# A gated-graph, attention kernel on one core: the last group's third stream in other banks and buffers, and a written order for the last passes

## The chip, the core and the metric

One core of a Trainium2 chip runs the whole program. The metric is device time in microseconds (us). Three runs of the kernel before took 1487.03 to 1487.71, median 1487.14.

## What is computed

The reference takes `x` (128 graphs of 64 nodes, 256 features, float32) and one 64x64 adjacency `adj`, and applies four graph layers, each followed by a residual and a layer norm. Cut to what matters:

```python
x = layernorm(x + L0(x, adj))   # three gated (GRU) steps: neighbour sum, z and r gates, tanh
x = layernorm(x + L1(x, adj))   # q k^T masked by adj, divided by its row norm, times v
x = layernorm(x + L2(x, adj))   # 8-head attention masked by adj, projection, o + layernorm(o)
x = layernorm(x + L3(x, adj))   # logits s1_i + s2_j, leaky relu, softmax; elu(att @ h + beta * h)
```

## The kernel before

The 128 graphs are cut into 16 groups of 512 rows (4 tiles of 128 tokens, two graphs in a tile). Each group passes through three streams of named chunks. Stream A is L0 and its norm (`turn_x`, `neighbours`, `gate_u` to `gate_v`, `update`, `turn_h`, `stats_x`, `normalise_x`). Stream B is L1, and L2 up to the attention output (`turn_y`, `products_t`, `relate`, `mix1`, `product_q/k/v`, `scores`, `softmax`, `turn_probs`, `attend`, `divide`). Stream C, the third, is the projection of L2, its norms, and L3 (`turn_c`, `project`, `residual2`, `products_s`, `products_s2`, `logits3`, `products_h`, `softmax3`, `turn_att`, `mix3`, `elu`). In one pass of the loop A works on group g+3 or g+2, B on g+2 or g+1, C on g+1 or g, so that three groups are in work at once. Groups are numbered 0 to 15 here; A, B and C of group 15 are the last work of the program.

The order is written out by hand. `ORDER` gives each chunk four phases, one for each of TensorE (PE), ScalarE (ACT), VectorE (DVE) and GpSimd (POOL); `run` sorts by the engine's phase modulo 1000, and the thousands say how many passes later the chunk runs. Every engine has its own queue in that order, and semaphores (`Signal`, counted by group) tie the engines together: an instruction that waits holds up all that stands behind it on its engine. The first passes and the last three, in which groups 13 to 15 run out, are the same table without the loop.

PSUM is split by stream: `psA` (2 banks) for A, `psB` (4) for B, `psC` (2) for C. So C of a group starts in `turn_c` only when C of the group before has read `psC` for the last time; PE waits for that in

```python
if n == 0 and not first(g):
    pe.wait_ge(elu_ready.s, elu_ready.at(g - 1, 2))
```

Stream C's buffers are `cTh`, `cTl` (the transposed input, split into a high and a low float32r part), `y3`, `y4`, `pre`, `h3`. A product with weights runs three times (high-high, high-low, low-high), in `parts3` (512 columns) or `token3` (256 columns); both record all their instructions on one line (L500, L515). Transposes of `turn` are L617.

In the last group, `spin_last` puts products on PE whose result in `psA` nobody reads: 28 ahead of the second `turn_y`, 7 and 40 ahead of the two `turn_c`, 6, 11, 5, 13, 5 and 10 elsewhere, 125 in all (L523). `spin_first` does so in group 0.

Of the kernel before, what the change touches and what calls it, by code (L numbers as in the profile page):

```python
# [14 lines left out]

# [11 lines left out]
P = 128  # L27
# [45 lines left out]
]  # L73

# [11 lines left out]
def gnn_kernel(nc, x, adj, w3, w3_b, u3, u3_b, w4, w4_b, w5, w5_b, u5, u5_b, Wq, Wk, Wv,  # L86
# [14 lines left out]
    with ExitStack() as ctx:  # L101
# [166 lines left out]

        def run(x, chunks, i):
            for stream, name, n, phase in sorted(ORDER, key=lambda entry: entry[3][x] % 1000):  # L270
                g = i + {"P": 3, "A": 3, "B": 2, "C": 1}[stream] - phase[x] // 1000
                if stream == "P" and not first(g):
                    continue
                if name in chunks and not (isinstance(g, int) and not 0 <= g < GROUPS):
                    chunks[name](g, n)

        def whole_program(eng, x, chunks):
# [4 lines left out]
            for i in range(GROUPS - 3, GROUPS):  # L282
                run(x, chunks, i)
# [7 lines left out]
        def _(sp):  # L291
# [47 lines left out]
        def _(pool):  # L339
# [65 lines left out]
            def project(g, n):  # L405
                for k in range(2):
# [17 lines left out]
        def _(pe):  # L424
# [196 lines left out]
            def turn_y(g, n):  # L621
                if n == 0 and not first(g):
                    pe.wait_ge(o_ready.s, o_ready.at(g - 1, T))
                if n == 1:
                    pe.wait_ge(norm2_copied.s, norm2_copied.at(g, 2))
                    spin_last(g, 28)
# [80 lines left out]
            def scores(g, n):  # L707
# [3 lines left out]
                if n == 0:  # L711
                    spin_last(g, 6)
# [13 lines left out]
            def turn_probs(g, n):  # L726

                for r in range(R):
                    spin_last(g, (11, 0, 5, 0)[r])
# [18 lines left out]
            def project(g, n):  # L748
                spin_last(g, 13)
                for t in range(T):  # L750
                    last = token3(tok(psC)[:, t, :], t, cTh, cTl, wph, wpl, slice(0, D), splitC(g, 0))
# [16 lines left out]

            def products_h(g, n):
                pe.wait_ge(e_added.s, e_added.at(g, 1))  # L770
                for t in range(T):
                    last = token3(tok(psC)[:, t, :], t, cTh, cTl, w3gh, w3gl, slice(0, D), splitC(g, 1))
                    if t % 2 == 1:
                        last.then_inc(h3_ready.s, 1)

            def turn_att(g, n):
                spin_last(g, 10)
                pe.wait_ge(att_ready.s, att_ready.at(g, 2))
                pe.wait_ge(h3_copied.s, h3_copied.at(g, 1))
                for t in range(T):  # L780
                    last = nc.tensor.transpose(psC[:, 0, t * P:(t + 1) * P], att_bd[:, t, :], ident[:, :])
                last.then_inc(attT_ready.s, 1)

            def mix3(g, n):
                pe.wait_ge(h3_copied.s, h3_copied.at(g, 2))
                pe.wait_ge(attT_copied.s, attT_copied.at(g, 1))
                for t in range(T):
                    last = nc.tensor.matmul(tok(psC)[:, t, :], attT[:, t, :], h3[:, t, :], start=True, stop=True)  # L788
# [12 lines left out]
        def _(act):  # L801
# [113 lines left out]
            def normalise(g, n):  # L915
                norm(g, n, 2, pre, (None, y3, y4)[n])
# [6 lines left out]
            def turn_c(g, n):  # L923
                for f in range(H):
                    act.wait_ge(cT_ready.s, cT_ready.at(g, n * H + f + 1))
                    nc.scalar.copy(cTh[:, f, :], psC[:, f, :]).then_inc(cTh_ready.s, 1)
# [77 lines left out]
        def _(dve):  # L1004
# [128 lines left out]
            def stats(g, n):  # L1133
                norm(g, n, 2, *((y3, o2_ready, 2), (pre, pre3_ready, 1), (pre, pre4_ready, 2))[n])
# [6 lines left out]
            def turn_c(g, n):  # L1141
                for f in range(H):
                    dve.wait_ge(cTh_ready.s, cTh_ready.at(g, n * H + f + 1))
                    TT(cTl[:, f, :], psC[:, f, :], f32(cTh[:, f, :]), ALU.subtract).then_inc(cTl_ready.s, 1)
# [50 lines left out]
            def project(g, n):  # L1195
                for k in range(2):
                    dve.wait_ge(proj_ready.s, proj_ready.at(g, k + 1))
                    TT(y3[:, 2 * k:2 * k + 2, :], tok(psC)[:, 2 * k:2 * k + 2, :],
                       bproj_bc[:, :].unsqueeze(1).to_broadcast([P, 2, D]), ALU.add).then_inc(o2_ready.s, 1)

            def residual2(g, n):
                if not first(g):
# [92 lines left out]
```

## Time and profile before

| | us |
|---|---|
| median of 3 runs (range) | 1487.14 (1487.03 to 1487.71) |
| the profiled execution, its own time | 1486.91 |
| its span | 1484.6 |
| PE busy in the span | 1434.5 (97%) |
| DVE busy | 1112.1 (75%) |
| ACT busy | 907.3 (61%) |
| POOL busy | 382.6 (26%) |

A timeline row reads: start, duration, engine, line, operation, output <- input, shape, count, and in brackets the engine's idle time before it and who ended it. A row of the chain of waits reads: start, duration, engine, output, line, count. Each row's duration of a matmul holds its pipeline's drain; the distance of two starts is what it costs in a series. PEclk is the clock granted to PE, 1.00 for 2.4 GHz and 0.50 for 1.2 GHz.

### The profile page before, as it was taken

What the parts mean: (1) busy time and instruction counts of PE and PEld (TensorE: products, weight loads), DVE (VectorE), ACT (ScalarE), POOL (GpSimd) and SP (SyncE); (2) the same over time, 40 slices, a digit from 0 to 9 for tenths busy, and PEclk for the clock granted to TensorE, in tenths of its full rate; (3) what the DMA queues carried; (4) which work ended last, traced back from release to release, by engine and by line L of the source; (5) the groups of instructions that cost most, each with busy time, mean ns of one, the idle gap of its engine ahead of it and who ended that gap; (6) DMA issues with size and microseconds to landing.
All of it is one profiled execution on the core that took longest, in us unless ns stands there. A gap on an engine that the chain in (4) does not pass through costs nothing.

```text
span 1484.6 us, 30667 instructions
## 1 busy us (share of the span) xinstructions
PE 1434.5 (97%) x11788; PEld 1233.5 (83%) x11788; DVE 1112.1 (75%) x2694; ACT 907.3 (61%) x1648; POOL 382.6 (26%) x367
## 2 busy tenths in 40 slices
PE   7999999999999999999999999999999999999885
PEld 6778788888888888888888888888888888888774
DVE  4555678778787877878787787878778787877665
ACT  4555566666666666666666666666666666666442
POOL 4111211404231240423124042312304231230312
PEclk9999999999999999999999999999999999999898
DMA  4010100001010000101000000100000010000000
GB/s 168 1 29 1 29 2 15 30 4 41 1 42 0 14 28 6 36 0 42 0 14 28 13 29 0 42 0 14 28 14 28 0 42 0 14 14 1 15 2 28
DMA packets 29339, 30.43 MB, mean 20 GB/s; under 512 B 1808, under 2 KB 28176, under 8 KB 29296
## 3 DMA queue, kind: packets, MB, share of 16 engines
q1 hardware_dynamic: 28672, 29.43, 6.2%
q8 instruction: 30, 0.49, 0.1%
q0 software_dynamic: 624, 0.40, 0.1%
q14 instruction: 13, 0.11, 0.0%
HBM read 21.44 MB, written 8.39 MB: 20 GB/s over the span
## 4 chain that ended last, share of the span: by engine, by line
PE 86%; DVE 7%; ACT 3%; issue 2%; POOL 1%; DMA 0%; DVEq 0%; SPq 0%; ACTq 0%; POOLq 0%
PE psA L500 45%; PE psB L500 9%; PE psC L515 6%; PE psB L515 6%; PE psA L555 4%; PE psA L607 3%; PE psC L788 2%; PE psB L676 2%; PE psB L617 2%; PE psB L732 2%; ACT vbd L963 1%; DVE h_tok L1106 1%; PE psC L617 1%; DVE al L1071 1%; PE psB L661 1%
## 5 line engine op out<-in xcount | busy, mean ns | idle before, releaser
L373 POOL TENSOR_TENSOR hl<-tr,hh 128x512 fp32r<-128x512 f32 x96 | 122.6, 1298 | 426.1 <-ACT hh L873 426.1
L861 ACT COPY tz<-psA 128x512 f32<-128x512 f32 x96 | 56.5, 588 | 122.7 <-PE psA L500 122.7
L1076 DVE SCALAR_TENSOR_TENSOR tr<-tr,h 128x512 f32<-128x512 f32 x96 | 76.2, 804 | 55.9 <-ACT tr L869 55.8
L869 ACT ACTIVATE tr<-psA,bias_r 128x512 f32<-128x512 f32 x96 | 66.1, 689 | 70.6 <-PE psA L500 70.6
L1071 DVE TENSOR_TENSOR al<-psA,ah 128x512 fp32r<-128x512 f32 x96 | 62.1, 685 | 57.9 <-ACT ah L856 57.9
L884 ACT ACTIVATE th<-psA,bias_h 128x512 f32<-128x512 f32 x96 | 66.1, 689 | 57.6 <-PE psA L500 57.5
L1063 DVE TENSOR_TENSOR hl<-h,hh 128x512 fp32r<-128x512 f32 x96 | 63.3, 688 | 44.2 <-ACT hh L851 42.8
L1082 DVE TENSOR_TENSOR tz<-psA,tz 128x512 f32<-128x512 f32 x96 | 66.3, 690 | 32.4 <-PE psA L500 32.4
L500 PE MATMUL psA<-hh,u3h 128*128 128x512 f32 x192 | 80.1, 417 | 5.5 <-DVE al L1071 5.5
L380 POOL TENSOR_TENSOR ln_rsA<-ln_veA,minus_half 128x4 f32<-128x4 f32 x16 | 20.0, 1249 | 251.7 <-DVE ln_nmA L1124 251.7
L1088 DVE TENSOR_TENSOR th<-th,h 128x512 f32<-128x512 f32 x96 | 65.9, 686 | 20.4 <-ACT th L884 20.4
L500 PE MATMUL psA<-hh,u5h 128*128 128x512 f32 x192 | 78.5, 409 | 0.0
L902 ACT ACTIVATE y<-pre,ln_nbC,ln_rsC 128x256 f32<-128x256 f32 x128 | 66.6, 596 | 18.7 <-POOL ln_nbC L384 18.7
L500 PE MATMUL psA<-ah,w5h 128*128 128x512 f32 x192 | 76.4, 398 | 0.0
L500 PE MATMUL psA<-hl,u5h 128*128 128x512 f32 x192 | 75.7, 394 | 0.0
L500 PE MATMUL psA<-hh,u5l 128*128 128x512 f32 x192 | 75.4, 393 | 0.0
L500 PE MATMUL psA<-al,w5h 128*128 128x512 f32 x192 | 75.4, 393 | 0.0
L500 PE MATMUL psA<-hl,u3h 128*128 128x512 f32 x192 | 75.3, 392 | 0.0
L500 PE MATMUL psA<-ah,w4h 128*128 128x512 f32 x192 | 75.3, 392 | 0.0
L500 PE MATMUL psA<-ah,w3h 128*128 128x512 f32 x192 | 75.3, 392 | 0.0
L500 PE MATMUL psA<-al,w3h 128*128 128x512 f32 x192 | 75.3, 392 | 0.0
L500 PE MATMUL psA<-al,w4h 128*128 128x512 f32 x192 | 75.2, 392 | 0.0
(235 smaller groups left out, 4586.5 us busy)
## 6 DMA issues: line engine op xcount, KB each, us to landing
x_in<-in_x_dram SPq DMA_DIRECT2D x16, 512.0 KB, 4.2
x_res<-in_x_dram SPq DMA_DIRECT2D x16, 512.0 KB, 3.5
out_dram<-y SPq DMA_DIRECT2D x16, 512.0 KB, 3.1
probs<-in_L_gnn_w_w_dram SPq DMA_DIRECT2D x2, 512.0 KB, 6.2
y<-in_L_gnn_w_qkv_dram SPq DMA_DIRECT2D x2, 384.0 KB, 10.2
probsT<-in_L_gnn_u_w_dram SPq DMA_DIRECT2D x2, 256.0 KB, 6.6
probsT<-in_L_gnn_w_w_dram SPq DMA_DIRECT2D x1, 512.0 KB, 7.4
pre<-in_L_gnn_Wv_dram SPq DMA_DIRECT2D x1, 256.0 KB, 7.9
```

The costliest lines, as they stand in the source:

```text
L373: nc.gpsimd.tensor_tensor(rhl[:, f, :], rh[:, f, :], rhh[:, f, :].bitcast(F32), ALU.subtract).then_inc(rhl_ready.s, 1)
L500: last = nc.tensor.matmul(out, w_[:, c, cols], x_[:, c, :], start=start and n == 0, stop=stop and n == 3 * H - 1, skip_group_check=reopened)
L515: last = nc.tensor.matmul(out, x_[:, c, rows], w_[:, c, cols], start=n == 0, stop=n == 3 * H - 1)
L555: last = nc.tensor.matmul(psA[:, f, t * P:(t + 1) * P], src[:, t, f * P:(f + 1) * P], adjT_bd[:, :], start=True, stop=True)
L869: nc.scalar.activation(tr[:, f, :], psA[:, f, :], ACT.Tanh, bias=bias_r[:, f:f + 1], scale=0.5).then_inc(tr_ready.s, 1)
L884: nc.scalar.activation(th[:, f, :], psA[:, f, :], ACT.Tanh, bias=bias_h[:, f:f + 1]).then_inc(th_ready.s, 1)
L902: nc.scalar.activation(dst[:, t, :], src[:, t, :], ACT.Identity, bias=ln_nb[s][:, t:t + 1], scale=ln_rs[s][:, t:t + 1]).then_inc(ln_out[s] ...
L1063: TT(hl[:, f, :], h[:, f, :], f32(hh[:, f, :]), ALU.subtract).then_inc(hl_ready.s, 1)
L1071: TT(al[:, f, :], psA[:, f, :], f32(ah[:, f, :]), ALU.subtract).then_inc(al_ready.s, 1)
L1076: nc.vector.scalar_tensor_tensor(out=rh[:, f, :], in0=tr[:, f, :], scalar=1.0, in1=h[:, f, :], op0=ALU.add, op1=ALU.mult).then_inc(rh_read ...
L1082: TT(tz[:, f, :], psA[:, f, :], tz[:, f, :], ALU.add).then_inc(zsum_ready.s, 1)
L1088: TT(th[:, f, :], th[:, f, :], h[:, f, :], ALU.subtract).then_inc(d_ready.s, 1)
```

## The change

C of group 15 works in other memory: its PSUM is `psA`, its buffers are those of stream A (`ah`, `al`, `x_in`, `tr`, `x_res`, `tz`), which A no longer needs by then. `third(g)` chooses. Its `turn_c` drops the wait for `elu_ready` of group 14. Only the spread of one logit vector over the columns (now `spread_s`, 8 small products) still writes `psC`, and carries that wait; in group 15 it stands after the first half of `products_h`, the exponential of the logits stands ahead of the copies of `h3`, and two of the four pairs of `dots` after `cTl`. The last three passes no longer use `ORDER`: a table `TAIL` gives each chunk of groups 13 to 15 a place on each engine. The products of `spin_last` are gone; those of group 0 stay.

```diff
+TAIL = [
+    ("gate_r", 1, 0, (0, 0, 0, 2)), ("neighbours", 2, 0, (0, 3, 0, 0)), ("gate_u", 2, 0, (1, 5, 0, 0)),
...
+Third = namedtuple("Third", "ps th tl y3 y4 pre h3")
...
+        def third(g):
+            if last_group(g):
+                return Third(psA, ah, al, x_in, tokens(tr), x_res, tokens(tz))
+            return Third(psC, cTh, cTl, y3, y4, pre, h3)
...
-            for i in range(GROUPS - 3, GROUPS):
-                run(x, chunks, i)
+            for name, n, back, place in sorted(TAIL, key=lambda entry: entry[3][x]):
+                if place[x]:
+                    chunks[name](GROUPS - 1 - back, n)
...
-            def spin_last(g, k):
-                if isinstance(g, int) and g == GROUPS - 1:
-                    pe.wait_ge(pre1_ready.s, pre1_ready.at(g, 2))
-                    spin(psA[:, 0, :], k)
...
             def turn_c(g, n):
-                spin_last(g, (7, 40)[n])
-                if n == 0 and not first(g):
+                c = third(g)
+                if n == 0 and not first(g) and not last_group(g):
                     pe.wait_ge(elu_ready.s, elu_ready.at(g - 1, 2))
-                turn(g, n, (o_tok, y3)[n], (o_ready, ln_out[2])[n], 0, psC, cT_ready)
+                turn(g, n, (o_tok, c.y3)[n], (o_ready, ln_out[2])[n], 0, c.ps, cT_ready)
...
-            def products_s2(g, n):
-
-                spin_last(g, 5)
+            def spread_s(g):
+
                 pe.wait_ge(s_ready.s, s_ready.at(g, 2 * T))
-                pe.wait_ge(cTl_ready.s, cTl_ready.at(g, 2 * H))
+                if last_group(g):
+                    pe.wait_ge(elu_ready.s, elu_ready.at(g - 1, 2))
+                else:
+                    pe.wait_ge(cTl_ready.s, cTl_ready.at(g, 2 * H))
...
             def products_h(g, n):
-                pe.wait_ge(e_added.s, e_added.at(g, 1))
-                for t in range(T):
-                    last = token3(tok(psC)[:, t, :], t, cTh, cTl, w3gh, w3gl, slice(0, D), splitC(g, 1))
+                c = third(g)
+                if not last_group(g):
+                    pe.wait_ge(e_added.s, e_added.at(g, 1))
+                for t in range(T):
+                    last = token3(tok(c.ps)[:, t, :], t, c.th, c.tl, w3gh, w3gl, slice(0, D), splitC(g, 1))
                     if t % 2 == 1:
                         last.then_inc(h3_ready.s, 1)
+                    if t == 1 and last_group(g):
+                        spread_s(g)
...
+            def exp3(g):
+                act.wait_ge(e_shift.s, e_shift.at(g, 1))
+                nc.scalar.activation(e3[:, :, :], e3[:, :, :], ACT.Exp).then_inc(e_exp.s, 1)
+
             def products_h(g, n):
+                c = third(g)
+                if last_group(g):
+                    exp3(g)
...
+                if n == 1 and last_group(g):
+                    dots(g, range(2, T))
...
             def residual2(g, n):
-                if not first(g):
+                c = third(g)
+                if not first(g) and not last_group(g):
                     dve.wait_ge(stored.s, stored.at(g - 1, 16))
```

The first place where the order moves is PE between L1's and L2's products of group 15. `ones_col` rows end `mix1`; `w3h` rows are unread products; `y2` is the input of L2; `y3` and `s_tok` are group 14's, of stream C. Before:

```order
L685 MATMUL psB<-ones_col,rel 64x1 [waits relsq_ready]
L685 MATMUL psB<-ones_col,rel 64x1 x7
L523 MATMUL psA<-w3h 128x512 [waits pre1_ready,norm2_copied]
L523 MATMUL psA<-w3h 128x512 x27
L617 MATMUL psB<-ident,y2 128x128 [waits y2_ready] x4
L617 MATMUL psB<-ident,y2 128x128 x4
L500 MATMUL psB<-yTh,qkvh 128x512 [waits yTh_ready]
```

and with the change:

```order
L731 MATMUL psB<-ones_col,rel 64x1 [waits relsq_ready]
L731 MATMUL psB<-ones_col,rel 64x1 x7
L664 MATMUL psC<-ident,y3 128x128 [waits y34_ready] x4
L664 MATMUL psC<-ident,y3 128x128 x4
L664 MATMUL psB<-ident,y2 128x128 [waits y2_ready,norm2_copied]
L664 MATMUL psB<-ident,y2 128x128 [waits y2_ready] x3
L664 MATMUL psB<-ident,y2 128x128 x4
L810 MATMUL psC<-ident,s_tok 64x64 [waits s_ready,cTl_ready]
L810 MATMUL psC<-ident,s_tok 64x64 x7
L555 MATMUL psB<-yTh,qkvh 128x512 [waits yTh_ready]
```

The 28 unread products went; 8 transposes of group 14 came ahead of `y2`, and 8 small products of group 14 ahead of `product_q`.

The second place is DVE from the softmax of group 15's attention (`probs`, `smax`) to the softmax of group 14's L3 (`e3`). Before:

```order
L1180 TENSOR_TENSOR probs<-probs,smax 128x512 [waits smax_ready] x2
L1228 TENSOR_TENSOR e3<-psC,s_tok 128x256 [waits att_ready,e_ready]
L1230 SCALAR_TENSOR_TENSOR e3<-e3 128x256 [waits e_added]
L1233 TENSOR_TENSOR e3<-e3,adj2 128x256 [waits e_leaky]
L1235 TENSOR_REDUCE e3max<-e3 128x4 [waits e_mask]
L1237 TENSOR_TENSOR e3<-e3,e3max 128x256 [waits e_max]
L1241 TENSOR_REDUCE e3sum<-e3 128x4 [waits e_exp]
L1243 RECIPROCAL e3inv<-e3sum 128x4 [waits e_total]
L1245 TENSOR_TENSOR e3<-e3,e3inv 128x256 [waits e_inv]
L1249 TENSOR_TENSOR att_bd<-e3,beta_eye 64x4x64 [waits e_norm]
```

and with the change:

```order
L1313 TENSOR_TENSOR e3<-e3,e3max 128x256 [waits e_max]
L1317 TENSOR_REDUCE e3sum<-e3 128x4 [waits e_exp]
L1319 RECIPROCAL e3inv<-e3sum 128x4 [waits e_total]
L1321 TENSOR_TENSOR e3<-e3,e3inv 128x256 [waits e_inv]
L1325 TENSOR_TENSOR att_bd<-e3,beta_eye 64x4x64 [waits e_norm]
L1325 TENSOR_TENSOR att_bd<-e3,beta_eye 64x4x64
L1240 TENSOR_TENSOR probs<-psB,mask_add 128x512 [waits score_ready]
L1240 TENSOR_TENSOR probs<-psB,mask_add 128x512
```

Group 14's whole softmax, with its wait for the exponential, now stands ahead of group 15's.

The third place is DVE after that: `rsum` and `o_tok` are `divide` of group 15, whose output `turn_c` of group 15 transposes; `y4`, `pre` and `ln_...C` are `elu` and the last norm of group 14. Before:

```order
L1187 RECIPROCAL rsum<-psB 128x32 [waits heads_ready]
L1192 TENSOR_TENSOR o_tok<-psB,rsum 128x4x2x32 [waits cT_ready,rsum_ready]
L1192 TENSOR_TENSOR o_tok<-psB,rsum 128x4x2x32 x3
L1256 TENSOR_SCALAR y4<-y4 128x512 [waits elu_exp]
L1258 TENSOR_TENSOR pre<-psC,y4 128x512 [waits elu_neg]
```

and with the change:

```order
L1333 TENSOR_SCALAR y4<-y4 128x512 [waits elu_exp]
L1335 TENSOR_TENSOR pre<-psC,y4 128x512 [waits elu_neg]
L1178 BN_STATS ln_stC<-pre 128x6 [waits pre4_ready] x4
L1182 BN_AGGR ln_mvC<-ln_stC 128x2 [waits ln_statsC]
L1182 BN_AGGR ln_mvC<-ln_stC 128x2 x3
L1188 TENSOR_SCALAR ln_veC<-ln_mvC 128x4 [waits ln_shiftC,ln_rstdC,ln_aggrC]
L1190 TENSOR_SCALAR ln_nmC<-ln_mvC 128x4
L1257 RECIPROCAL rsum<-psB 128x32 [waits heads_ready]
L1262 TENSOR_TENSOR o_tok<-psB,rsum 128x4x2x32 [waits cT_ready,rsum_ready]
```

`divide` of group 15 moved behind `elu` and the norm of group 14.

## Rows read from the trace of the kernel before

**Rows 1.** The page: busy time by engine, and the chain by engine

```profile
PE 1434.5 (97%) x11788; PEld 1233.5 (83%) x11788; DVE 1112.1 (75%) x2694; ACT 907.3 (61%) x1648; POOL 382.6 (26%) x367
...
PE 86%; DVE 7%; ACT 3%; issue 2%; POOL 1%; DMA 0%; DVEq 0%; SPq 0%; ACTq 0%; POOLq 0%
```

**Rows 2.** Windows: width, busy of PE, PEld, DVE, ACT, POOL; PEclk, DMA, GB/s

```profile
1370.00:1373.00 3.00, 1.19 (x7) 0.94 (x8) 2.71 (x12) 0.59 (x1) 0.00 (x0) 1.00 0.00 0
1373.00:1383.30 10.30, 7.55 (x29) 6.15 (x28) 8.96 (x25) 6.07 (x12) 5.57 (x7) 0.50 0.00 0
1383.30:1434.50 51.20, 45.52 (x488) 37.59 (x488) 31.57 (x96) 22.60 (x44) 8.96 (x9) 1.00 0.03 12
1434.50:1437.90 3.40, 3.40 (x10) 2.69 (x9) 1.12 (x2) 1.03 (x2) 0.28 (x1) 0.50 0.00 0
1458.40:1461.80 3.40, 3.24 (x11) 2.45 (x10) 3.23 (x14) 1.32 (x3) 0.00 (x0) 0.50 0.00 0
```

**Rows 3.** Chain of waits in order of time, from 1287 us on

```profile
1287.41 1.73 PE psC L788 x8
...
1347.63 11.24 PE psA L500 x48
...
1411.02 2.76 PE psB L515 x24
1413.81 0.58 ACT vbd L963
...
1418.18 1.20 DVE probs L1170 x2
...
1424.14 0.61 DVE probs L1180
...
1439.22 0.70 DVE pre L1258
1439.97 1.09 PE psC L617 x8
...
1444.05 2.89 PE psC L515 x24
```

**Rows 4.** PE's timeline, from 1362 us on

```profile
1362.28 1.91 PE L732 MATMUL psB<-ident,probs 128*128 128x128 f32 x16
...
1372.47 3.21 PE L788 MATMUL psC<-h,attT 128*128 128x256 f32 x8 [0.77 <-ACT attT L987]
1378.42 1.97 PE L617 MATMUL psC<-ident,o_tok 128*128 128x128 f32 x8 [2.75 <-DVE pre L1258]
...
1395.51 6.64 PE L523 MATMUL psA<-w3h 128*128 128x512 f32 x28 [0.41 <-DVE norm L1157]
...
1429.56 2.10 PE L742 MATMUL psB<-vbd,probsT 128*64 128x66 f32 x64
...
1459.58 2.42 PE L523 MATMUL psA<-w3h 128*128 128x512 f32 x5
```

**Rows 5.** DVE's timeline: `turn_h` of 15, `softmax3` of 13, `divide` of 15

```profile
1367.80 1.29 DVE L1106 TENSOR_TENSOR h_tok<-psA,x_res 128x512 f32<-128x512 f32 x2 [0.95 <-PE psA L607]
1369.00 0.41 DVE L1241 TENSOR_REDUCE e3sum<-e 128x4 f32<-128x256 f32 x1
...
1370.12 0.87 DVE L1249 TENSOR_TENSOR att_bd<-e,beta_eye 64x256 f32<-64x256 f32 x2
...
1433.02 1.42 DVE L1192 TENSOR_TENSOR o_tok<-psB,rsum 128x256 f32<-128x256 f32 x4
```

**Rows 6.** ACT's timeline: first cast of `turn_c` 14, `normalise_y` 15, copies of `h3`

```profile
1379.58 0.59 ACT L926 CAST cTh<-psC 128x512 fp32r<-128x512 f32 x1 [1.31 <-PE psC L617]
...
1401.83 2.07 ACT L902 ACTIVATE y<-pre,ln_nbB,ln_rsB 128x256 f32<-128x256 f32 x4 [8.84 <-POOL ln_nbB L384]
...
1429.66 0.59 ACT L979 COPY h<-psC 128x512 f32<-128x512 f32 x1 [0.83 <-PE psC L515]
```

**Rows 7.** POOL's timeline: second half of group 14's `elu` sum

```profile
1440.00 1.27 POOL L417 TENSOR_TENSOR pre<-pre,y 128x512 f32<-128x512 f32 x1 [1.09 <-DVE pre L1258]
```

More of the change, by code:

```diff
@@ L16 @@
+from collections import namedtuple
 from contextlib import ExitStack
@@ L73 @@
 ]
+TAIL = [
+    ("gate_r", 1, 0, (0, 0, 0, 2)), ("neighbours", 2, 0, (0, 3, 0, 0)), ("gate_u", 2, 0, (1, 5, 0, 0)),
+    ("gate_r", 2, 0, (3, 6, 3, 4)), ("gate_z", 2, 0, (4, 8, 4, 0)), ("gate_w", 2, 0, (5, 0, 0, 0)),
+    ("gate_v", 2, 0, (6, 9, 0, 0)), ("update", 2, 0, (0, 0, 6, 0)), ("turn_h", 2, 0, (9, 0, 8, 0)),
+    ("stats_x", 0, 0, (0, 0, 9, 5)), ("normalise_x", 0, 0, (0, 16, 0, 0)), ("stats_y", 0, 1, (0, 0, 0, 1)),
+    ("product_q", 0, 1, (0, 0, 0, 8)), ("product_k", 0, 1, (0, 1, 0, 0)), ("product_v", 0, 1, (0, 2, 0, 0)),
+    ("softmax", 0, 1, (0, 7, 1, 0)), ("softmax", 1, 1, (0, 10, 5, 0)), ("turn_probs", 0, 1, (8, 13, 0, 0)),
+    ("attend", 0, 1, (12, 0, 0, 0)), ("divide", 0, 1, (0, 0, 11, 0)), ("turn_y", 0, 0, (14, 18, 14, 0)),
+    ("products_t", 0, 0, (16, 20, 0, 0)), ("products_v", 0, 0, (17, 21, 0, 0)), ("relate", 0, 0, (18, 22, 18, 0)),
+    ("mix1", 0, 0, (19, 0, 20, 11)), ("residual1", 0, 0, (0, 0, 21, 0)), ("turn_y", 1, 0, (21, 26, 25, 0)),
+    ("stats_y", 0, 0, (0, 0, 22, 13)), ("product_q", 0, 0, (23, 27, 0, 14)), ("product_k", 0, 0, (24, 28, 0, 0)),
+    ("normalise_y", 0, 0, (0, 25, 0, 0)), ("product_v", 0, 0, (26, 29, 0, 0)), ("scores", 0, 0, (28, 0, 0, 0)),
+    ("scores", 1, 0, (29, 0, 0, 0)), ("scores", 2, 0, (30, 0, 0, 0)), ("scores", 3, 0, (31, 0, 0, 0)),
+    ("softmax", 0, 0, (0, 35, 28, 0)), ("softmax", 1, 0, (0, 36, 29, 0)), ("turn_probs", 0, 0, (34, 37, 0, 0)),
+    ("attend", 0, 0, (35, 0, 0, 0)), ("divide", 0, 0, (0, 0, 32, 0)), ("stats", 1, 2, (0, 0, 0, 3)),
+    ("turn_c", 1, 2, (0, 4, 0, 0)), ("products_s2", 0, 2, (2, 0, 0, 0)), ("logits3", 0, 2, (0, 0, 2, 0)),
+    ("products_h", 0, 2, (7, 11, 0, 0)), ("softmax3", 0, 2, (0, 12, 7, 0)), ("turn_att", 0, 2, (10, 14, 0, 0)),
+    ("mix3", 0, 2, (11, 0, 0, 0)), ("elu", 0, 2, (0, 15, 10, 6)), ("stats", 2, 2, (0, 0, 12, 7)),
+    ("normalise", 2, 2, (0, 19, 0, 0)), ("turn_c", 0, 1, (13, 17, 13, 0)), ("project", 0, 1, (15, 0, 15, 9)),
+    ("stats", 0, 1, (0, 0, 16, 10)), ("residual2", 0, 1, (0, 0, 17, 0)), ("stats", 1, 1, (0, 0, 19, 12)),
+    ("turn_c", 1, 1, (20, 24, 24, 0)), ("products_s", 0, 1, (0, 0, 23, 0)), ("normalise", 1, 1, (0, 23, 0, 0)),
+    ("products_s2", 0, 1, (22, 0, 0, 0)), ("logits3", 0, 1, (0, 0, 26, 0)), ("products_h", 0, 1, (27, 31, 0, 0)),
+    ("softmax3", 0, 1, (0, 32, 27, 0)), ("turn_att", 0, 1, (32, 33, 0, 0)), ("mix3", 0, 1, (33, 0, 0, 0)),
+    ("elu", 0, 1, (0, 34, 30, 15)), ("stats", 2, 1, (0, 0, 31, 16)), ("normalise", 2, 1, (0, 39, 0, 0)),
+    ("turn_c", 0, 0, (36, 38, 33, 0)), ("project", 0, 0, (37, 0, 34, 17)), ("stats", 0, 0, (0, 0, 35, 18)),
+    ("residual2", 0, 0, (0, 0, 36, 0)), ("stats", 1, 0, (0, 0, 37, 19)), ("turn_c", 1, 0, (38, 41, 39, 0)),
+    ("products_s", 0, 0, (0, 0, 38, 0)), ("normalise", 1, 0, (0, 40, 0, 0)), ("products_s2", 0, 0, (25, 0, 0, 0)),
+    ("logits3", 0, 0, (0, 0, 40, 0)), ("products_h", 0, 0, (39, 42, 0, 0)), ("softmax3", 0, 0, (0, 30, 41, 0)),
+    ("turn_att", 0, 0, (40, 43, 0, 0)), ("mix3", 0, 0, (41, 0, 0, 0)), ("elu", 0, 0, (0, 44, 42, 20)),
+    ("stats", 2, 0, (0, 0, 43, 21)), ("normalise", 2, 0, (0, 45, 0, 0)),
+]
@@ L711, in scores @@
                 if n == 0:
-                    spin_last(g, 6)
                     pe.wait_ge(qk_copied.s, qk_copied.at(g, 4))
@@ L780, in turn_att @@
                 for t in range(T):
-                    last = nc.tensor.transpose(psC[:, 0, t * P:(t + 1) * P], att_bd[:, t, :], ident[:, :])
+                    last = nc.tensor.transpose(c.ps[:, 0, t * P:(t + 1) * P], att_bd[:, t, :], ident[:, :])
                 last.then_inc(attT_ready.s, 1)
             def mix3(g, n):
+                c = third(g)
                 pe.wait_ge(h3_copied.s, h3_copied.at(g, 2))
@@ L915, in normalise @@
             def normalise(g, n):
-                norm(g, n, 2, pre, (None, y3, y4)[n])
+                c = third(g)
+                norm(g, n, 2, c.pre, (None, c.y3, c.y4)[n])
             def turn_y(g, n):
@@ L1133, in stats @@
             def stats(g, n):
-                norm(g, n, 2, *((y3, o2_ready, 2), (pre, pre3_ready, 1), (pre, pre4_ready, 2))[n])
+                c = third(g)
+                norm(g, n, 2, *((c.y3, o2_ready, 2), (c.pre, pre3_ready, 1), (c.pre, pre4_ready, 2))[n])
             def turn_y(g, n):
@@ L1252, in elu @@
             def elu(g, n):
+                c = third(g)
                 for k in range(2):
```

74 lines of the change are left out of this document (44 added, 30 removed).

## The prediction

> **What bounds the kernel now.** I read the page first. PE is busy 97% of the span and holds 86% of the chain that ended last [rows 1], so for most of the program only less work on PE would shorten it. The change takes none away there: on every engine the order is the same up to about 1350 us, where the last gate step of group 15 runs. I then read the windows over the rest, where the groups run out and nothing new fills PE. Between 1370 and 1373 us PE is busy 1.19 of 3.00 us [rows 2]. From there the end is set by a line of dependent steps over all engines, and the chain of waits shows them one by one. Two things are to be seen. First, group 15's third stream begins with its transposes at 1439.97, right after the last `elu` of group 14 at 1439.22 [rows 3], although its input `o_tok` was written from 1433.02 in 1.42 us [rows 5]: it waited 5.5 us for two PSUM banks. Second, PE's clock falls where PE pauses, even with the unread products in place: 0.50 was granted for 10.3 us from 1373.0, and for 3.4 us each from 1434.5 and 1458.4 [rows 2].
>
> Prices at both clocks, from the timeline and the chain. A 512-column product costs 0.23 us in a series at full clock (48 in 11.24) [rows 3] and 0.48 at half (5 in 2.42) [rows 4]. Eight transposes take 1.09 [rows 3] against 1.97 [rows 4]. `mix3` takes 1.73 [rows 3] against 3.21 [rows 4]. The 24 products of one `token3` chunk take 2.89 at full clock [rows 3]; twice that is my estimate at half.
>
> **The change, step by step.** Each step is the time by which it moves what follows; minus is earlier.
>
> *a. Group 13's third stream comes forward: -2.8.* `products_h` of group 13 now starts where `turn_probs` did, at 1362.28 [rows 4]. Its 24 products end at 1365.2, the second copy (0.2 to arrive, 0.59 [rows 6]) at 1366.0, and the exponential at 1366.4. DVE then runs `softmax3`, ahead of `turn_h` instead of behind it. Before, it lasted from 1369.00 to 1370.99 (1370.12 + 0.87), and 1.48 us more passed until `mix3` at 1372.47 [rows 4, 5]. The same 1.99 + 1.48 from 1366.4 leads to 1369.9, and `mix3` to 1371.6, at full clock since PE has hardly paused. From its end to the first transpose of `turn_c` of group 14 there were 2.74 us; now `divide` (1.42 + about 0.35 for the reciprocal) stands behind `elu` on DVE and adds 1.8, so the first cast, which was at 1379.58 [rows 6], comes at 1376.4: 3.2 earlier. `turn_h` pays 0.6 for it (it was at 1367.80 [rows 5]), which the wait for `turn_c` hides. On ACT the norm and the cast of group 14 now stand ahead of `normalise_y` of group 15, and I take 0.4 back: `normalise_y` starts at 1399.0 in place of 1401.83. Were `mix3` still at half clock, 1.5 would be lost. Bounds -2.8 to -1.3.
>
> *b. The clock in the middle: +1.5.* PE ends `mix1` near 1392. Twenty-eight unread products (6.64 us [rows 4]) kept it busy until 1402. Now it has eight sparse transposes until `y2` comes, so I expect the clock to fall as at 1373. The last four transposes of `y2` then cost 0.45 more, `spread_s` of group 14, now ahead of `product_q`, about 0.9 (an estimate: 8 small products), and the first four or so of the 24 products of q and k 0.25 each: 2.3, of which I let 0.8 vanish in waits for the casts of `y2` that ran there before. Four, because the clock rose at 1383.3 when PE had worked without a pause since 1378.42 [rows 2, 4], and after less in the other two cases. Bounds: -0.1 with no fall, +3.5 if it takes twice as long to rise.
>
> *c. DVE's queue at the scores: +1.6.* Before, `product_v` ended at 1413.78 (1411.02 + 2.76) and the softmax of group 15 began at 1418.18, 4.4 us later [rows 3]. Now DVE first waits for the exponential of group 14, which on ACT stands behind four copies of `vbd` (0.58 and a little each [rows 3]: 2.4) and two of `h3` (1.2), then takes 0.35, and DVE's `softmax3` 1.99: 6.0. The scores are ready 1.5 us before that and wait. What waits behind them in turn is all of group 15.
>
> *d. From the softmax to the end of `project` 15: -8.1.* Before, 22.2 us: from 1424.75 (1424.14 + 0.61) to 1446.94 (1444.05 + 2.89) [rows 3]. In between PE ran `products_h`, `turn_att` and `mix3` of group 14, then waited for its `elu`. All that is over now. Two paths remain up to `divide`. On PE and ACT: last exponential 0.65, four transposes 1.0, copy 0.9 with arrival, `attend` 2.10 [rows 4] at full clock and up to 4.2 at half: 4.7 to 6.8. On DVE and POOL: `elu` of group 14 (two pairs, 2.3, the second op 0.70 [rows 3]), POOL's second sum 1.27 [rows 7], and the norm 1.5: 5.1. I take 5.8. Then `divide` 1.8 [rows 5]; transposes, cast and low part 2.1 to 2.75; the last 21 of 24 products 2.5 to 5.1. The sum is 11.1 at full clock and 16.4 at half; PE works in short bursts here, some after a pause, and I take 14.1. Bounds -11.1 to -5.8. The unread products removed here cost nothing: they ran inside waits, and 13 of them a little beyond.
>
> *e. The last stretch: +0.7.* From `project` on, DVE, POOL and ACT do the same as before up to the transposes of `y3`. Then `spread_s` runs after half of `products_h`, with the logits beside the other half; the exponential no longer waits for a copy. At full clock that saves 1.4. But 40 + 5 + 10 unread products kept PE warm there. At half clock the saving is 0.1, and `turn_att` and `mix3` lose about 1.2, the second half of `elu` 0.3. Bounds -1.4 to +1.4; I lean to the cold side.
>
> The sum is -2.8 + 1.5 + 1.6 - 8.1 + 0.7 = -7.1. The profiled execution took 1486.91 in all, 2.3 beyond its span of 1484.6; that gives 1479.8. The median stands 0.23 above the profiled one, so I predict **1480.0**.
>
> On b and e the rows say that the clock falls after pauses and comes back within about 5 us of work. The Trainium skill ("TensorE: Matmul & The Clock Gate", Part 1, "What's actually happening") puts it the other way round: "the default state is throttled, and activity releases the throttle." By that every burst of the tail starts at half clock, which speaks against the change. The three stretches at 0.50 agree. It is the first rival when pushed to its end.
>
> **Rivals.**
>
> *The clock does not come back (slower).* Without unread products no burst after 1392 is dense enough. Then q and k cost 24 x 0.25 = 6.0 in place of the 1.0 in b, `product_v` 2.8 more, d and e lie at their bad bounds (+2.3, +0.7), and a loses its 1.5: 12.3 worse, 1492.3. It decides once the half clock lasts through some 14 us of PE's work in series. Against it: it came back each time during work of the same kind [rows 2].
>
> *The two streams stay tied (no change).* PE no longer waits for `elu` of group 14, but DVE now does `elu` and the norm of group 14 ahead of `divide` of group 15. I have `mix3` of group 14 ending some 2 us before the softmax of group 15 ends. If it is late by 7 or 8 us, as it would be if `softmax3` or `turn_att` lost their places to other work, d shrinks to about -2.5: 1485.6. Against it: each step of that path has its row, and none is near 5 us.
>
> *All at full clock (much faster).* All good bounds together: -2.8 - 0.1 + 1.6 - 11.1 - 1.4 = -13.8, 1473.3. Against it: the clock fell three times even before.
>
> **How the numbers follow.** I give my sum 0.80, the full clock 0.07, the tied streams 0.08, the lost clock 0.05. The bounds of a to e together reach from -13.8 to -0.6. They will not all fall to one side; the root of the squares of the distances is about 4.0 on the good side and 3.5 on the bad, and the clock ties b, d and e together, so I widen by a quarter: 1475.0 to 1484.5. A measurement of this kernel can tell about 0.2% from no change, 3.0 us, so faster means below 1484.2. My sum falls short of that in about one case in twenty: faster 0.83, same 0.11, slower 0.06.
>
> **What would show it.** In the profile after: a, the first cast of `turn_c` of group 14 near 1376.4; b, PEclk 0.50 somewhere between 1394 and 1406, and `product_v` ending near 1412.4; c, DVE idle ahead of `softmax3`, and the softmax of group 15 starting near 1418.5; d, the transposes of group 15 near 1433 with no wait for `elu`, `project` over near 1439; e, the last `mix3` above 2.5 us. I am wrong if the softmax of group 15 ends later than 1429, if the first transposes of group 15 come after 1436, or if the clock stays at 0.50 through all of q, k and v.

## The result and the profile after

| | before | after |
|---|---|---|
| median, us (range, 7 runs each, in turn on one chip) | 1487.14 (1481.93 to 1487.71) | 1482.18 (1480.62 to 1484.51) |
| the profiled execution, its own time | 1486.91 | 1483.08 |
| its span | 1484.6 | 1480.6 |

Faster by 4.96 us between the medians (0.33%), where -7.1 was forecast; the time lies inside the range. The ratio of the means is 0.9972 (4.1 us), with a 95% interval from 0.9959 to 0.9986.

The page of after, busy time and the chain by engine; 125 products fewer on PE than in [rows 1], and the same chain:

```profile
PE 1413.7 (95%) x11663; PEld 1216.1 (82%) x11663; DVE 1111.8 (75%) x2694; ACT 906.8 (61%) x1648; POOL 382.9 (26%) x367
...
PE 86%; DVE 7%; ACT 3%; issue 2%; POOL 0%; DMA 0%; DVEq 0%; SPq 0%; ACTq 0%; POOLq 0%
```

The chain of waits of after, in order of time (start, duration, engine, output, line, count). L555 and L570 are the products with weights, L664 the transposes, L786 `attend`, L835 and L843 `turn_att` and `mix3`:

```profile
1348.19 3.00 PE psA L555 x12
...
1398.58 0.61 ACT y L957
...
1403.09 6.42 PE psB L555 x24
1409.51 2.84 PE psB L570 x24
1412.37 0.58 ACT vbd L1020
...
1418.29 1.29 DVE probs L1240 x2
...
1428.31 3.78 PE psB L786 x64
...
1432.98 0.33 PE psA L664
...
1435.80 4.36 PE psA L570 x24
...
1450.33 0.48 PE psA L664
...
1464.66 2.06 PE psA L843 x4
...
1472.25 0.76 DVE ln_stC L1178 x2
```

It answers to [rows 3]. The first gate product of group 15's last step, which heads both, started at 1347.63 before and at 1348.19 here, though no instruction ahead of it differs; so 0.56 is taken off the starts of after wherever they are set against before or the forecast below. The chain now goes from `attend` through `divide` to the transposes of group 15 at 1432.98, in place of 1439.97, and no `elu` stands right ahead of them.

The windows of after at the stretches with the lower clock, and then two between them (columns as in [rows 2]):

```profile
1394.70:1404.60 9.90, 8.00 (x36) 5.18 (x37) 8.68 (x33) 6.28 (x12) 3.68 (x3) 0.50 0.00 0
1425.00:1431.90 6.90, 5.56 (x72) 5.16 (x72) 4.74 (x15) 3.25 (x6) 3.53 (x3) 0.51 0.01 2
1435.30:1438.70 3.40, 2.90 (x13) 2.93 (x14) 0.95 (x2) 2.08 (x5) 0.00 (x0) 0.50 0.11 39
1442.50:1459.80 17.30, 8.78 (x47) 7.05 (x48) 11.48 (x46) 3.25 (x6) 2.39 (x3) 0.52 0.00 0
1462.40:1480.00 17.60, 4.87 (x12) 3.24 (x12) 5.24 (x15) 3.85 (x7) 3.74 (x4) 0.51 0.09 30
...
1405.00:1425.00 20.00, 15.50 (x216) 13.33 (x214) 9.65 (x20) 8.94 (x17) 0.00 (x0) 1.00 0.01 2
1431.90:1435.30 3.40, 1.91 (x12) 0.95 (x9) 2.12 (x6) 0.96 (x2) 0.32 (x2) 1.00 0.00 0
```

PE works at 1.2 GHz through four spells and at the end, which answer to three spells in [rows 2]. The long one begins in the wait for group 15's norms, and takes in the transposes of `y3` and some two thirds of `products_h`. PE's timeline shows the price: `attend` took 3.75 beside 2.10 in [rows 4], and the last `mix3` 3.75. The transposes between them ran in the stretch at 1.00; what paces them there is `o_tok`, which DVE writes piece by piece:

```profile
1428.31 3.75 PE L786 MATMUL psB<-vbd,probsT 128*64 128x66 f32 x64 [0.68 <-ACT probsT L1031]
1432.98 1.76 PE L664 MATMUL psA<-ident,o_tok 128*128 128x128 f32 x8 [0.92 <-DVE o_tok L1262]
...
1464.66 3.75 PE L843 MATMUL psA<-tz,attT 128*128 128x256 f32 x8 [0.77 <-ACT attT L1052]
```

DVE's timeline shows two waits:

```profile
1416.26 0.42 DVE L1317 TENSOR_REDUCE e3sum<-e 128x4 f32<-128x256 f32 x1 [10.12 <-ACT e L1035]
...
1430.75 0.16 DVE L1190 TENSOR_SCALAR ln_nmC<-ln_mvC 128x4 f32<-128x4 f32 x1
1432.11 0.36 DVE L1257 RECIPROCAL rsum<-psB 128x32 f32<-128x32 f32 x1 [1.20 <-PE psB L786]
```

DVE stood idle for 10.12 us until group 14's exponential came, with the scores of group 15 behind it. And `divide` of group 15 waited 1.20 us for `attend`, not for the norm of group 14 ahead of it on DVE. POOL's timeline shows a third wait, at the end, ahead of its second sum in the last `elu`:

```profile
1470.96 1.26 POOL L472 TENSOR_TENSOR x_res<-x_res,x_in 128x512 f32<-128x512 f32 x1 [1.09 <-DVE x_res L1335]
```

### The profile page after: what moved, and what is told of

It is laid out like the page before. It is cut to its first block, busy times and chain, and to the rows that moved or that the text cites. A ratio compares the mean times of both kernels' runs of the same rounds, so it can differ in the third digit from the quotient of the medians.

```text
span 1480.6 us, 30414 instructions
## 1 busy us (share of the span) xinstructions
PE 1413.7 (95%) x11663; PEld 1216.1 (82%) x11663; DVE 1111.8 (75%) x2694; ACT 906.8 (61%) x1648; POOL 382.9 (26%) x367
## 4 chain that ended last, share of the span: by engine, by line
PE 86%; DVE 7%; ACT 3%; issue 2%; POOL 0%; DMA 0%; DVEq 0%; SPq 0%; ACTq 0%; POOLq 0%
PE psA L555 45%; PE psB L555 9%; PE psB L570 6%; PE psC L570 6%; PE psA L602 4%; PE psA L654 3%; PE psB L722 2%; PE psB L664 2%; PE psB L776 2%; PE psC L843 2%; ACT vbd L1020 1%; DVE h_tok L1172 1%; PE psC L664 1%; PE psB L707 1%; DVE al L1137 1%
## 5 line engine op out<-in xcount | busy, mean ns | idle before, releaser
L555 PE MATMUL psA<-hh,u3h 128*128 128x512 f32 x192 | 80.1, 417 | 5.5 <-DVE al L1137 5.5
L433 POOL TENSOR_TENSOR ln_rsA<-ln_veA,minus_half 128x4 f32<-128x4 f32 x16 | 20.3, 1270 | 248.5 <-DVE ln_nmA L1190 248.5
L555 PE MATMUL psA<-hh,u5h 128*128 128x512 f32 x192 | 78.4, 408 | 0.0
L555 PE MATMUL psA<-ah,w5h 128*128 128x512 f32 x192 | 76.3, 398 | 0.0
L555 PE MATMUL psA<-hl,u5h 128*128 128x512 f32 x192 | 75.7, 394 | 0.0
L555 PE MATMUL psA<-hh,u5l 128*128 128x512 f32 x192 | 75.5, 393 | 0.0
L555 PE MATMUL psA<-al,w5h 128*128 128x512 f32 x192 | 75.4, 393 | 0.0
L555 PE MATMUL psA<-ah,w4h 128*128 128x512 f32 x192 | 75.4, 393 | 0.0
L555 PE MATMUL psA<-hl,u3h 128*128 128x512 f32 x192 | 75.3, 392 | 0.0
L555 PE MATMUL psA<-al,w3h 128*128 128x512 f32 x192 | 75.3, 392 | 0.0
L555 PE MATMUL psA<-ah,w3h 128*128 128x512 f32 x192 | 75.3, 392 | 0.0
L555 PE MATMUL psA<-al,w4h 128*128 128x512 f32 x192 | 75.2, 392 | 0.0
L555 PE MATMUL psA<-hh,u3l 128*128 128x512 f32 x192 | 75.2, 392 | 0.0
```

The lines of the kernel that those rows point to most:

```text
L555: last = nc.tensor.matmul(out, w_[:, c, cols], x_[:, c, :], start=start and n == 0, stop=stop and n == 3 * H - 1, skip_group_check=reopened)
```

## The experiments

The experiments ran in three sets, e1 to e4, e5 to e8 and e9 to e11, each on one chip in turn with the kernel before, whose median there was 1486.36, 1487.18 and 1486.69; the ratios are to those runs. Since the part ahead of the last passes varies from one run to the next (last section), I cut the trace of each at places that all have, and compare the pieces. A runs from the first gate product of group 15's last step to the start of group 15's attention softmax (steps a to c of the prediction), B from there to the end of `project` of group 15 (step d), C from there to the span's end (step e).

| kernel | median, us (range) | ratio to before [95%] | A | B | C | A+B+C |
|---|---|---|---|---|---|---|
| before | 1487.14 (1481.93 to 1487.71) | | 70.55 | 28.76 | 37.66 | 136.97 |
| after | 1482.18 (1480.62 to 1484.51) | 0.9972 [0.9959, 0.9986] | 70.10 | 21.86 | 40.45 | 132.41 |
| e1_old_no_unread | 1493.46 (1492.75 to 1497.16) | 1.0054 [1.0040, 1.0068] | 72.79 | 31.21 | 41.65 | 145.65 |
| e2_banks_alone | 1493.07 (1489.76 to 1496.73) | 1.0047 [1.0033, 1.0062] | 72.62 | 31.29 | 40.13 | 144.04 |
| e3_table_alone | 1483.98 (1481.93 to 1486.54) | 0.9989 [0.9976, 1.0002] | 69.68 | 22.82 | 42.33 | 134.83 |
| e4_wait_back | 1482.25 (1479.75 to 1484.63) | 0.9978 [0.9965, 0.9991] | 71.10 | 21.70 | 39.65 | 132.45 |
| e5_unread_last | 1479.57 (1478.69 to 1479.86) | 0.9949 [0.9935, 0.9962] | 70.01 | 21.81 | 37.72 | 129.54 |
| e6_unread_mid | 1481.12 (1478.85 to 1483.00) | 0.9961 [0.9948, 0.9975] | 68.40 | 21.69 | 39.63 | 129.72 |
| e7_unread_all | 1478.59 (1477.38 to 1479.31) | 0.9942 [0.9928, 0.9955] | 68.45 | 21.08 | 37.27 | 126.80 |
| e10_e7_again | 1477.96 (1474.25 to 1480.24) | 0.9944 [0.9922, 0.9965] | 68.35 | 21.73 | 39.31 | 129.39 |
| e8_unread_order | 1474.94 (1473.91 to 1475.60) | 0.9918 [0.9904, 0.9931] | 69.84 | 19.00 | 38.17 | 127.01 |
| e9_e8_again | 1475.86 (1473.91 to 1476.99) | 0.9934 [0.9914, 0.9955] | 68.36 | 19.07 | 38.13 | 125.56 |
| e11_order_no_unread | 1482.23 (1479.11 to 1486.26) | 0.9979 [0.9965, 0.9993] | 70.76 | 18.98 | 40.94 | 130.68 |

The pieces are of one trace each. The two pairs of the same kernel (e7 and e10, e8 and e9) differ by up to 1.5 us in A, 0.65 in B, 2.0 in C and 2.6 in all; smaller differences between single traces are not read below unless two pairs show them or a row gives the reason. Two of these differences have their reason in the clock: the same products met a spell at half clock in one trace and not in the other. In e8 the spell fell on the products of q and k in A, in e10 on the last `mix3` in C:

```profile
1399.10:1402.50 3.40, 3.40 (x17) 2.69 (x14) 3.26 (x7) 0.45 (x2) 2.12 (x1) 0.50 0.02 5
...
1462.30:1465.70 3.40, 3.38 (x8) 2.50 (x8) 0.64 (x2) 0.60 (x1) 0.00 (x0) 0.50 0.00 0
```

### Which part brings the gain: e1 to e4

**e1**, the kernel before without the unread products of the last group:

```diff
 def spin_last(g, k):
-    if isinstance(g, int) and g == GROUPS - 1:
-        pe.wait_ge(pre1_ready.s, pre1_ready.at(g, 2))
-        spin(psA[:, 0, :], k)
+    return
```

> The kernel before without the 125 unread products, with its old order, banks and buffers. Order theory (the written table brings the gain, the lost unread products give part of it back): slower than before by 3 to 6 us, 1490 to 1493, since the second q and k products, the last transposes and the last mix run at half clock. Rival (the unread products stood on the path and cost time themselves): 0 to 2 us faster than before, 1485 to 1487.

It was slower than before by 0.54%, more than the 3 to 6 us expected, and its last stretch longer by 8.7 us: 2.2 in A, 2.5 in B, 4.0 in C. Its chain has the same steps as that of before, with PE's longer:

```profile
1407.47 7.64 PE psB L500 x24
...
1448.67 4.88 PE psC L515 x24
...
1469.98 4.54 PE psC L515 x24
```

The second is `project` of group 15, which took 2.89 before [rows 3]; the clock granted from 1445.9 to 1452.7 was 0.50. So taking out work that nobody reads costs 8.7 us in the old order, and the change pays a price of that kind too.

**e2**, the changed kernel with the last passes in the old order, so that only banks and buffers differ from e1:

```diff
-for name, n, back, place in sorted(TAIL, key=lambda entry: entry[3][x]):
-    if place[x]:
-        chunks[name](GROUPS - 1 - back, n)
+for i in range(GROUPS - 3, GROUPS):
+    run(x, chunks, i)
```

> The changed kernel, but with the old order in the last passes: other banks and buffers for the last group, no unread products. Order theory: within 2 us of the run with neither (1489 to 1492), as VectorE still does the elu and norm of group 14 ahead of the low part of group 15 and TensorE has the mix of group 14 ahead of its transposes. Rival (the banks free group 15): 6 us faster than the run with neither, 1483 to 1486.

Slower than before by 0.47%, and B is as long as in e1 (31.29 and 31.21). In the chain of e2 the steps between softmax and `project` of group 15 are still those of group 14:

```profile
1437.31 0.59 ACT h L1042
...
1440.29 0.67 PE psC L834 x4
...
1444.72 1.04 POOL pre L471
...
1448.91 0.60 DVE al L1211
...
1449.65 4.92 PE psA L569 x24
```

Free banks alone let the transposes of group 15 start earlier, 20.3 us after the softmax began in place of 22.5 in e1, but not `project`: the low part of its input (`al`) stands on DVE behind the `elu` and the norm of group 14, since every queue still has the third stream of group 14 ahead of that of group 15.

**e3**, the new order with the old banks, buffers and waits (the spread of group 15 and its exponential go back to the places that those require):

```diff
 def last_group(g):
-    return isinstance(g, int) and g == GROUPS - 1
+    return False
...
-("products_s2", 0, 0, (25, 0, 0, 0)), ... ("softmax3", 0, 0, (0, 30, 41, 0)),
+("products_s2", 0, 0, (38.5, 0, 0, 0)), ... ("softmax3", 0, 0, (0, 42.5, 41, 0)),
```

> The changed kernel's table, but with the old banks and buffers for the last group, so with the wait for elu of group 14 and with the spread ahead of products_h; no unread products. Order theory: 0 to 1.5 us slower than the changed kernel, 1482 to 1484. Rival (the banks free group 15): no better than the kernel before, 1487 or more.

Against e1 the last stretch is 10.8 us shorter, 3.1 in A and 8.4 in B. Against the changed kernel it is 2.4 longer, 1.0 in B and 1.9 in C, with A 0.4 shorter. The 1.0 in B is not the banks': `project` took 5.5 in place of 4.4, as it also did in e4, and the transposes follow `divide` as closely as in after (0.96 and 0.87). The part in C has its reason in the chain: from the norm of `y3` (L957) to the exponential of `elu` (L1058) e3 took 19.08 us and after 17.07, since in e3 the logits wait for the spread ahead of all 24 products, and the products stand behind it. The same piece took 18.41 in e1 and 16.67 in e2, the other pair.

**e4**, the changed kernel with the wait for group 14's `elu` back in `turn_c` of group 15:

```diff
-if n == 0 and not first(g) and not last_group(g):
+if n == 0 and not first(g):
     pe.wait_ge(elu_ready.s, elu_ready.at(g - 1, 2))
```

> The changed kernel with the wait for elu of group 14 put back ahead of the last group's transposes, all else as it is. Order theory: the wait is over by then (VectorE does that elu ahead of divide), so the same as the changed kernel within its scatter, 1481 to 1484. Rival (the wait is what was removed): slower than the changed kernel by 3 us or more, 1485 and above.

No difference: 1482.25 beside 1482.18, B 21.70 beside 21.86. In the new order `divide` stands behind group 14's `elu` on DVE, so this wait is over when PE comes to it: that `elu` ended at 1430.24, and the transposes began at 1434.35. In this trace the half clock fell on other work than in after, `attend` at full clock and `project` at half (24 products in 5.48, against 4.36), and B came out the same:

```profile
1430.77 2.10 PE L786 MATMUL psB<-vbd,probsT 128*64 128x66 f32 x64 [1.28 <-ACT probsT L1031]
...
1437.07 5.48 PE psA L570 x24
```

Of e1 to e4 together: the written order gives about 10.8 us, the other banks and buffers 1.5 to 1.9 in C, through the logits of group 15, the dropped wait nothing, and the lost unread products take most of it back.

### What the clock costs: e5 to e7

The three kernels are the changed one with unread products back in places where PE waits. They use `psC` or `psA` once the last reader there is done:

```diff
+def unread(bank, ready, count, k):
+    pe.wait_ge(ready.s, count)
+    for _ in range(k):
+        nc.tensor.matmul(bank, w3h[:, 0, 0:P], w3h[:, :, :].rearrange("p c o -> p (c o)"), start=True, stop=True)
```

**e5** has 40 ahead of the transposes of `y3` of group 15, and 10 ahead of its `turn_att`:

```diff
 def turn_c(g, n):
+    if n == 1:
+        unread_c(g, 40)
...
 def turn_att(g):
+    unread_c(g, 10)
```

> The changed kernel with 50 unread products put back in the last stretch alone: 40 ahead of the last group's second transposes and 10 ahead of turn_att, written to the first of the third stream's old banks, which is free by then. Clock theory (the last stretch lost 2.1 us more than forecast because all of it ran at half clock): 2 to 4 us faster than the changed kernel, 1478 to 1480. Rival (the last stretch is slow through its new order, the spread inside products_h): no change, 1482 or more.

A and B are those of after; C is 37.72 in place of 40.45, the 37.66 of before. The chain of e5 at the end, beside 2.06 for the first half of `mix3` in after:

```profile
1463.06 1.12 PE psA L862 x4
...
1464.20 0.61 ACT tr L1077
...
1468.69 0.77 DVE ln_stC L1197 x2
```

From the exponential to the last statistics 4.49 us, and 5.50 in after: there the second half of `mix3` came 1.70 after the first, and POOL idled 1.09 ahead of its second sum. From the first transpose of `y3` to the last statistics the four traces without these 50 products took 21.09 (e4, e6) and 21.92 (after, e11), the five with them 18.70 to 19.14 and, in e10, 20.74, where the half clock fell on `mix3` all the same.

**e6** has 14 ahead of the transposes of group 14's `y3`, and 5 ahead of the second `turn_y` of group 15, the place where before had 28:

```diff
 def turn_y(g, n):
+    unread_a(g, 5)
...
 def turn_c(g, n):
+    if n == 1 and g_is(g, 14):
+        unread_a(15, 14)
```

> The changed kernel with 19 unread products put back in the middle alone, 14 ahead of group 14's second transposes and 5 ahead of group 15's second ones, written to the first stream's free banks. Clock theory: the q and k products run at full clock, 1 to 2.3 us faster than the changed kernel, 1480 to 1481. Rival (what is won there is lost again in the queue of VectorE, which waits for group 14's exponential): under 0.5 us.

A is 68.40, 1.7 less than in after; that is the +1.8 of step b. The products of q and k took 5.71 here and 6.42 in after:

```profile
1401.09 5.71 PE psB L555 x24
```

The other traces agree: A is 68.35 to 68.45 in e7, e9 and e10, which have these products too (69.84 in e8, with its spell), and 70.01 to 71.10 in after, e4, e5 and e11, which do not have them. By the medians e6 gains 1.1 on after, with ranges that overlap.

**e7** has the places of e5 and e6 and a few between, in `turn_probs` and ahead of `attend` of group 15 and ahead of `turn_att` of group 14:

```diff
+    unread_a(g, (4, 0, 5, 0)[r])
...
+    unread_a(g, 2)
...
+    if g_is(g, 14):
+        unread_a(15, 5)
```

> The changed kernel with both sets of unread products, and 16 more around the last softmax: 5 ahead of group 14's turn_att, 4 and 5 inside the last turn_probs, 2 ahead of the last attend. Clock theory: all the stretches add, 5 to 8 us faster than the changed kernel, 1474 to 1477. Rival (late unread products delay the transposes they precede): no better than the better of the two runs with one set.

1478.59, 3.6 below after and 8.6 below before, where 5 to 8 below after was expected. It is what e5 (2.6) and e6 (1.1) gave together, so no gain of the 16 products more is shown: `attend` ran at full clock in e4 and e6 without them. With `attend` at full clock the chain of e7 comes to `divide` by the other path, and `project` after it ran mostly at half clock (21 of its products in 4.26):

```profile
1425.89 0.70 DVE pre L1361
...
1426.66 1.04 POOL pre L472
...
1428.02 1.28 POOL pre L472
...
1429.32 0.77 DVE ln_stC L1204 x2
...
1430.88 0.27 DVE rsum L1283
...
1435.07 4.26 PE psA L570 x21
```

DVE holds `divide` of group 15 back for `elu` and the norm of group 14, which nothing of group 15 needs.

### One more order on DVE: e8 to e11

**e8** is e7 with `divide` of group 15, and the low part of its transposes, ahead of group 14's last norm on DVE:

```diff
-("divide", 0, 0, (0, 0, 32, 0)), ... ("turn_c", 0, 0, (36, 38, 33, 0)),
+("divide", 0, 0, (0, 0, 30.1, 0)), ... ("turn_c", 0, 0, (36, 38, 30.2, 0)),
```

> As the run with all unread products, and on VectorE divide and the low part of group 15 stand ahead of group 14's last norm. Queue theory (at full clock attend ends before that norm does, so the norm delays divide): 0.5 to 1.2 us faster than the run with all unread products alone. Rival: the same within 0.5 us.

**e9** and **e10** are e8 and e7 again, word for word, and **e11** is the changed kernel with e8's order and no unread products in the last group.

> The run with all unread products and with divide ahead of group 14's norm, once more. In the traces of the first runs the two kernels took the same 127 us from the last gate step of group 15 on, and differed by 4.3 us ahead of it, where they are the same program. Scatter theory (what lies ahead of the last passes varies from loading to loading by its clock): the last stretch again 126.5 to 127.5 us, and the median of the whole within 2 us of the other kernel run here. Rival (the order itself is worth the 3.6 us): 3 us or more faster than the other again, with the last stretch shorter.

> The run with all unread products, once more, for comparison with the one above. Scatter theory: last stretch 126.5 to 127.5 us. Rival: as there.

> The changed kernel, no unread products, with divide and the low part of group 15 ahead of group 14's last norm on VectorE. Clock theory (at half clock attend ends after that norm, so it delays nothing): the last stretch within 0.5 us of the changed kernel's 132.4. Rival (the norm stands on the path): 1 us or more shorter.

B is 19.00, 19.07 and 18.98 in the three kernels with this order, and 21.08 to 21.86 in the six with the change's own (after, e4 to e7, e10). The chain of e9 below shows why: `divide` follows `attend` at once, and PE's products come before its clock has fallen. The first part is the smaller one. Against e4, e6, e7 and e10, where `attend` ran at full clock too, `divide` comes 0.5 us earlier after the start of the softmax (12.06 in e8, e9 and e11, and 12.54); the rest is `project`, 24 products in 3.2 to 3.3 against 4.8 to 5.5 in those four. That the shorter wait is what keeps the clock up fits all nine traces, but no run changes the one without the other. The chain of e9:

```profile
1425.02 2.12 PE psB L809 x64
...
1427.16 0.37 DVE rsum L1283
...
1431.44 2.73 PE psA L570 x21
```

By the medians e8 and e9 (1474.94, 1475.86) lie 3.65 and 2.10 below e7 and e10; of e8, 0.5 to 1.2 was expected. The 3.65 is not the order's: in the traces e8's last stretch is 0.2 longer than e7's (B is 2.1 shorter, A 1.4 longer through its spell, C 0.9 longer), and it began 4.3 earlier, at 1345.49 against 1349.80, behind the same instructions. Between e9 and e10 the last stretch differs by 3.8, 2.7 in B and 1.2 in C, where e10 had its spell. So the order is worth 2 to 3 us, all of it in B.

Without the unread products the gain in B is there too. The theory put down for e11, that `attend` at half clock would hide the norm's delay, did not hold, and its rival came: in its trace `attend` and `project` ran at full clock:

```profile
1430.20 2.12 PE psB L786 x64
...
1436.62 2.64 PE psA L570 x21
```

The last stretch of e11 is 1.7 shorter than that of after. Its median is that of after (1482.23); in the traces the last stretch of e11 began 1.3 later (1349.52 against 1348.19), which takes most of that back. e8 is the best version: below before by 0.82% and, on repetition, 0.66%, and all its runs (1473.91 to 1476.99 with the repetition) lie below those of after as well.

## Why the prediction was right, and where it was off

The starts of after with 0.56 taken off, step by step.

- **a, -2.8 forecast, -3.8 measured.** The first cast of `turn_c` of group 14 came at 1376.03 (1376.4 was forecast; its own terms, 1371.6 + 2.74 + 1.8 and half of 1.09 for four transposes, lead to 1376.7). `normalise_y` began at 1398.02 (1399.0), against 1401.83 in [rows 6]: the 0.4 that I took back for ACT was not lost, and the lead grew a little. `mix3` of group 13 ran at full clock, 1.97 in its row where before had 3.21 [rows 4].
- **b, +1.5 forecast, +1.8 measured.** The clock fell where it was expected, from 1394.7 to 1404.6, and came back within the products of q and k (6.42 us for 24). `product_v` ended at 1411.79 (1412.4). e6 takes this term back.
- **c, +1.6 forecast, +1.5 measured.** DVE waited for the exponential behind four copies of `vbd` and two of `h3`, and the softmax began at 1417.73 (1418.5).
- **d, -8.1 forecast, -6.9 measured.** The prediction's reason for the gain, that group 15 "waited 5.5 us for two PSUM banks", does not hold: with other banks and the old order its transposes began 2.2 us earlier, but `project` did not (e2), and with the new order the wait for the banks costs nothing (e4). What held it was the place of group 14's work in the queues. The path was the right one, with `attend` as the later of the two ahead of `divide`. From the softmax's end at 1424.96 to `project`'s end at 1440.15 it took 15.2 us, where I took 14.1 between 11.1 at full clock and 16.4 at half: `attend` ran at 0.51 for nearly all of its 3.75 us, 7.15 from softmax to `divide` against my 4.7 to 6.8. (The 11.1 added the shorter of the two paths, 4.7; with the 5.1 of the other it is 11.5.)
- **e, +0.7 forecast, +2.8 measured.** This is the step that failed, by its size. The prediction had `turn_att` and `mix3` lose "about 1.2, the second half of `elu` 0.3", with +1.4 as the bad end. In after, from the first transpose of `y3` to the last statistics 21.92 us passed, and 19.21 before (1457.13 to 1476.34). Of these 2.7, `turn_att` up to the exponential lost 1.4 (3.97 in place of 2.57), the stretch from there to the statistics 1.0, three times my term, since POOL's second sum waited; and from the transposes to `turn_att` the new order, which I had 0.1 faster at half clock, was 0.3 slower. e5 shows the cause: with 50 unread products and nothing else changed, the piece is 19.14. The size hangs on where the half clock falls: e4 and e6, at 21.09, lost 0.8 less.

The sum of the measured steps is -3.8 + 1.8 + 1.5 - 6.9 + 2.8 = -4.6; with the later start of 0.56 it is the -4.0 between the spans. That a ran 1.0 further than forecast hid part of what d and e missed. That the total came out so near is in part luck.

That the clock ties d and e together fits this trace. Together they missed by 3.3 us, both on the cold side, and a little more than their two bad ends allowed (2.3 and 0.7). The rule of the Trainium skill quoted in the prediction ("TensorE: Matmul & The Clock Gate", Part 1, "What's actually happening") agrees with the trace in that in after `y2`'s transposes, `attend`, `project` and `products_h`, each behind a wait, all began in a stretch with 0.50 to 0.52 granted. That every burst of the tail starts at half clock, as the prediction drew from it, the trace does not bear out: `turn_att` of group 14, behind a wait of 1.61, and the transposes of group 15, behind 0.92, began in stretches with 1.00.

Of the rivals, the lost clock did not come: PE was back at full clock by 1404.6, within q and k. The tied streams did not come as a slower B, but the mechanism was near: in the trace of after the norm of group 14 ended at 1430.91, 1.2 us ahead of `attend`, and in e4, e6, e7 and e10 it was the one that ended last. The full clock did not come either. e9, with unread products and the better order, ran at 1.00 from 1350 to 1444 us and took 1475.86, near the 1473.3 of that rival:

```profile
1350.00:1444.00 94.00, 83.30 (x756) 68.19 (x751) 72.75 (x205) 44.45 (x83) 28.50 (x27) 1.00 0.04 12
1444.00:1453.00 9.00, 6.71 (x41) 5.60 (x42) 5.04 (x21) 3.15 (x6) 0.05 (x1) 0.67 0.01 3
```

## What to carry to other kernels

Where groups run out, the order in which each engine takes the last pieces decides, and freeing banks or dropping a wait brings little while a queue still has the other work ahead (e2, e4). A change that takes unread products out of waits has to be priced in every later burst, also in the second halves that other engines wait for; putting them back into the new order is a separate gain. When one cover is removed (`attend` at half clock), look which path ends just behind it: here one place on DVE gave 0.5 us of waiting, and with it `project` ran at full clock, 2 to 3 us in all. Where a spell at half clock falls differs between traces of the same kernel, and moved one piece by 2 us (e7, e10), so such gains are to be read from several traces.

## What was unexpected in the hardware

The same instructions, up to the last passes, took different times from run to run: the first gate product of group 15's last step started between 1345.49 (e8) and 1350.66 us (e2) in the 13 traces, and beside e1 to e4 the kernel before ran between 1480.93 and 1491.48 us. Part of it is the clock early in the program. In before, after, e5, e7, e9, e10 and e11 PEclk was 0.72 or 0.73 from 156 to 162 us, and 1.00 in the other six; from 36 to 43 us it was 0.52 to 0.76 in e1 to e4, and 1.00 in the other nine. e7 lost 1.7 us more than after between 140 and 1349 us, with PEclk at 1.00 from 162 to 1340 in both. What brings these spells, and that last difference, stays open.
